# DLRM tower: last macro reordered, first macro's ids spread by TensorE, first tile's indices in their own transfer

### What is the reference?

```python
e = stack([tbl_f[ids[:, f]] for f in range(27)], axis=1)      # 2048 x 27 x 128
dot = einsum('bnd,bmd->bnm', e, e)
z = dot.reshape(2048, 27 * 27)[:, lower_triangle]             # 351 pairs
h = concatenate([z, dense_ctx], axis=1)                       # 367
h = maximum(h @ W_top1 + b_top1, 0)                           # 512
h = maximum(h @ W_top2 + b_top2, 0)                           # 256
y = h @ W_top3
```

### What was edited?

Four things are edited.

- The first macro's ids come in once, as 6 rows of 512 in one transfer. VectorE casts them, and TensorE spreads each row over the partitions by a product with a broadcast column of the identity, into a bank that holds products later. ScalarE shifts the ids from there.
- The tables are loaded in one row behind it; the last two use other places on their way. Look-up (0, 4) goes behind the turning of tile 0.
- The index transfer is cut in two: the columns of the first tile, and the rest.
- In the last macro the products of each tile are one piece. Layer 3 of macro 5 goes ahead of the look-up, the products of tile 14 ahead of layer 1 of macro 6, the turned features of tile 14 ahead of layer 2, and the tail's layer-1 and layer-2 units are dealt out anew, on other banks.

```diff
-    EARLY = NGR - 1
-    looks = [(m, g) for m in range(MACROS) for g in range(NGR) if g < EARLY or m not in GATHER_ALL]
+    EARLY = 4
+    looks = [(m, g) for m in range(MACROS) for g in range(NGR) if g < NGR - 1 or m not in GATHER_ALL]
...
-        PLACE = [0, 1, 2, 3, 4, 5, 6, 0, 4, 6, 5]
+        PLACE = [0, 1, 2, 3, 4, 5, 6, 0, 1, 3, 2]
...
+        first_ids = feats_t[0:NGR, 0:2, :].bitcast(i32).rearrange("p c b -> p (c b)")
+        first_ids_f = feats[:, :, :].rearrange("p h i -> p (h i)")[0:NGR, 0:2 * MACRO]
...
-        tail_banks = [[mlp[1], mlp[0], mlp[0], mlp[1]], [look[0], look[1], look[2], look[3]]]
+        last_turned = [look[use_of["turn", TILES - 1, g] % BANKS] for g in range(TG)]
+        tail_banks = [[mlp[1], last_turned[1], mlp[0], mlp[1]],
+                      [last_turned[2], last_turned[3], last_turned[0], last_turned[2]]]
...
-            for g in range(EARLY):
-                load_ids(0, g)
-                load_table(2 * g)
-                load_table(2 * g + 1)
-            load_table(NO - 1)
-            load_ids(0, EARLY)
+            sp.dma_start(first_ids, ids_t.rearrange("m f b -> (m f b)")[0:NGR * 2 * MACRO].rearrange("(g i) -> g i", g=NGR)
+                         ).then_inc(first_ids_in, 16)
+            for k in range(NO):
+                load_table(k)
...
-            pool.wait_ge(index_in, 16)
+            pool.wait_ge(first_index_in, 16)
             for use, (t, g) in enumerate(turns):
                 r = use % RING
+                if (t, g) == (1, 0):
+                    pool.wait_ge(index_in, 16)
...
+            def spread_ids(g):
+
+                if g >= 2:
+                    pe.wait_ge(ids_shifted, g - 1)
+                nc.tensor.matmul(prod[:, g % 2, :], ident[0:NGR, g:g + 1].broadcast_to([NGR, P]), first_ids_f,
+                                 start=True, stop=True).then_inc(ids_spread, 1)
...
             def macro(m):
                 turn_rows(2 * m)
-                if m > 0:
-                    look_up(m, 4)
+                if m == LAST:
+                    layer3(m - 2)
+                look_up(m, 4)
                 if (m, 5) in look_no:
                     look_up(m, 5)
-                if m > 1:
+                if 1 < m < LAST:
                     layer3(m - 2)
...
-                if m > 0:
-                    layer1(m - 1, 2 * m if m == LAST else None)
+                if m == LAST:
+                    products(2 * m, 0, QUADS)
+                if m > 0:
+                    layer1(m - 1)
                 turn_rows(2 * m + 1, 0, None if m < LAST else TG - 1)
+                if m == LAST:
+                    turn_tail(0)
                 if m > 0:
                     layer2(m - 1)
...
+            pe.wait_ge(first_ids_cast, 1)
+            spread_ids(0)
+            spread_ids(1)
             for g in range(EARLY):
                 look_up(0, g)
+                spread_ids(g + 2)
             for m in range(MACROS):
                 macro(m)
-            turn_rows(TILES - 1, TG - 1)
-            turn_tail(0)
-            layer1_tail(0, TILES - 1)
+            turn_rows(TILES - 1, TG - 1, TG)
+            layer1_tail(0, 0, 2)
+            turn_rows(TILES - 1, TG)
             layer3(LAST - 1)
-            layer2_tail(0)
+            products(TILES - 1, 0, QUADS)
+            layer1_tail(0, 2)
             turn_tail(1)
+            layer2_tail(0, 0, 1)
             layer1_tail(1)
+            layer2_tail(0, 1)
+            layer2_tail(1)
             layer3_tail(0)
-            layer2_tail(1)
             layer3_tail(1)
...
-                ids = id_rows[use % 2][0:ROWS_P, 0:n * MACRO].rearrange("p (a b) -> p a b", b=PIECE)
+                ids = id_rows[use % 2][:, :] if m > 0 else prod[:, g % 2, :]
+                ids = ids[0:ROWS_P, 0:n * MACRO].rearrange("p (a b) -> p a b", b=PIECE)
...
-            act.dma_start(index[:, :], index_t).then_inc(index_in, 16)
+            act.dma_start(index[:, 0:NG], index_t[:, 0:NG]).then_inc(first_index_in, 16)
+            act.dma_start(index[:, NG:], index_t[:, NG:]).then_inc(index_in, 16)
...
             relu1_tail(0)
+            relu1_tail(1)
             relu2_tail(0)
-            relu1_tail(1)
             relu2_tail(1)
...
+            dve.wait_ge(first_ids_in, 16)
+            nc.vector.tensor_copy(first_ids_f, first_ids).then_inc(first_ids_cast, 1)
             dve.wait_ge(consts_made, N_CONSTS)
```

More of the change, by code:

```diff
@@ L119, in build @@
             bank_uses += [("turn", 2 * m + h, g) for g in range(len(row_groups(2 * m + h)))]
-            after = [(m, 4)] * (m > 0) + [(m, 5), (m + 1, 0), (m + 1, 1)] if h == 0 else [(m + 1, 2), (m + 1, 3)]
+            after = [(m, 4), (m, 5), (m + 1, 0), (m + 1, 1)] if h == 0 else [(m + 1, 2), (m + 1, 3)]
             bank_uses += [("look", *x) for x in after if x in look_no]
@@ L153, in build @@
         y_row = sb("y_row", [1, MACRO])
-        places = [emb[2][:, :, :, :].rearrange("p q s f -> p (q s f)")[:, i * 1024:(i + 1) * 1024] for i in range(3)]
+        places = [emb[2][:, :, :, :].rearrange("p q s f -> p (q s f)")[:, i * 1024:] for i in range(3)]
         places += [byj[:, :, :, :].rearrange("p h j i -> p (h j i)"), h1[:, :, :].rearrange("p n b -> p (n b)"),
                    w1_sb[:, :, :].rearrange("p c n -> p (c n)"), w2_sb[:, :, :].rearrange("p c n -> p (c n)")]
-        PLACE = [0, 1, 2, 3, 4, 5, 6, 0, 4, 6, 5]
+        PLACE = [0, 1, 2, 3, 4, 5, 6, 0, 1, 3, 2]
         coming = [places[PLACE[k]][0:ROWS_P, 0:CHUNKS[k] * DIM].rearrange("p (c d) -> p c d", c=CHUNKS[k])
                   for k in range(NO)]
+        first_ids = feats_t[0:NGR, 0:2, :].bitcast(i32).rearrange("p c b -> p (c b)")
+        first_ids_f = feats[:, :, :].rearrange("p h i -> p (h i)")[0:NGR, 0:2 * MACRO]
         look = [ctx.enter_context(nc.psum_tensor(f"look{i}", [P, BANK], f32)) for i in range(BANKS)]
@@ L175, in build @@
         lo_made = sem("lo_made")
+        first_index_in = sem("first_index_in")
         index_in = sem("index_in")
         rows_in = [sem(f"rows_in{r}") for r in range(RING)]
+        first_ids_in = sem("first_ids_in")
+        first_ids_cast = sem("first_ids_cast")
+        ids_spread = sem("ids_spread")
         ids_in = [sem(f"ids_in{s}") for s in range(2)]
@@ L213, in load_ids @@
                 use = look_no[m, g]
-                if use >= 2:
+                if use >= NGR + 2:
                     sp.wait_ge(ids_shifted, use - 1)
@@ L337, in products @@
                         pe.wait_ge(blocks_turned, t)
+                    else:
+                        pe.wait_ge(ids_shifted, NGR)
                 e = emb[t % SLOTS]
@@ L377, in turn_feats, with layer1 @@
                 last.then_inc(turned_full, 1)
-            def layer1(u, t=None):
+            def layer1(u):
                 pe.wait_ge(turned_read, u * 2 + 2)
@@ L388, in layer1 @@
                         last.then_inc(l1_full, 1)
-                    if t is not None:
-                        products(t, n * QUADS // N1, (n + 1) * QUADS // N1)
             def layer2(u):
@@ L404, in turn_tail @@
                 pe.wait_ge(pairs_packed, LAST + h + 1)
+                if h == 0:
+                    pe.wait_ge(l1_read, LAST * 2)
                 for c in range(KC):
@@ L407, in turn_tail, with layer1_tail, layer2_tail @@
                 last.then_inc(turned_full, 1)
[L409 to L425, removed]
+            def layer1_tail(h, first=0, last=N1):
+                if first == 0:
+                    pe.wait_ge(turned_read, LAST * 2 + h + 1)
+                    if h == 0:
+                        pe.wait_ge(dense_in, LAST * 16 + 16)
+                        pe.wait_ge(look_read, use_of["turn", TILES - 1, 1] + 1)
+                for n in range(first, last):
+                    done = layer1_units(tail_banks[h][1], n * P, n, h * P, (h + 1) * P)
+                if last == N1:
+                    done.then_inc(l1_full, 1)
+            def layer2_tail(h, first=0, last=N2):
+                if first == 0:
+                    pe.wait_ge(l1_read, LAST * 2 + h + 1)
+                    if h == 0:
+                        pe.wait_ge(l2_read, LAST)
+                for n in range(first, last):
+                    done = layer2_units(tail_banks[h][2], n * P, n, h * P, (h + 1) * P)
+                if last == N2:
+                    done.then_inc(l2_full, 1)
             def layer3_tail(h):
@@ L502, in shift_ids @@
                 use = look_no[m, g]
-                act.wait_ge(ids_in[use % 2], 16 * (use // 2 + 1))
+                if m > 0:
+                    act.wait_ge(ids_in[use % 2], 16 * ((use - NGR) // 2 + 1))
+                else:
+                    act.wait_ge(ids_spread, g + 1)
                 if use >= 2:
@@ L556, in macro @@
                 copy_turned(2 * m, 0, 3)
-                if m > 0:
+                if m == 0:
+                    round_table(NO - 1)
+                else:
                     shift_ids(m + 1, 0)
@@ L560, in macro @@
                 if m == 0:
```

(13 more changed lines are left out.)

### What does the profiler show before the change?

One profiled execution on the slowest core, in us unless ns is written; L12 is line 12 of the kernel. 1 busy time (PEld: TensorE's weight loads), 2 busy tenths in 40 slices (PEclk: granted clock), 3 DMA queues, 4 the chain that ended last, 5 costly groups with the idle time before them and its releaser, 6 DMA issues.

```text
span 375.3 us, 13585 instructions
## 1 busy us (share of the span) xinstructions
PE 340.5 (91%) x6150; PEld 310.7 (83%) x6150; DVE 245.1 (65%) x314; ACT 154.8 (41%) x294; POOL 260.8 (69%) x274
## 2 busy tenths in 40 slices
PE   0576679999999999999999999999999999979986
PEld 0566578899899998989999998999899999967765
DVE  2697289779729893779548992889357991840321
ACT  3465722543353525354344434263435435130411
POOL 3788777777777777777777777777777777777000
PEclk9999969999999999999999999999999999998999
DMA  7999627525223433233333432324323332221000
GB/s 182 242 235 239 152 80 191 142 52 142 65 64 105 105 98 76 80 81 108 74 79 88 107 111 55 87 79 111 71 79 87 107 82 58 52 56 54 11 3 0
DMA packets 18173, 36.51 MB, mean 97 GB/s; under 512 B 5740, under 2 KB 7029, under 8 KB 18116
## 3 DMA queue, kind: packets, MB, share of 16 engines
q0 software_dynamic: 8448, 17.32, 18.8%
q1 hardware_dynamic: 9268, 18.06, 18.8%
q10 hardware_dynamic: 400, 0.27, 0.3%
HBM read 35.62 MB, written 0.01 MB: 95 GB/s over the span
## 4 chain that ended last, share of the span: by engine, by line
PE 84%; DMA 9%; ACT 3%; issue 2%; DVE 1%; SPq 1%; ACTq 0%
PE look L322 22%; PE look L324 19%; PE prod L342 13%; PE mlp L355 11%; PE look L302 8%; PE mlp L361 7%; DMA emb<-in_tbl 6%; DMA id_rows<-in_ids_t 2%; PE mlp L350 2%; PE mlp L400 1%; ACT shifted L510 1%; PE look L355 1%; SPq L207 1%; ACT table_hi L488 1%; ACT emb L494 1%
## 5 line engine op out<-in xcount | busy, mean ns | idle before, releaser
L280 POOL DMA_INDIRECT rows<-in_tbl,index x264 | 259.8, 984 | 85.5 <-issue 78.4
L641 DVE TENSOR_SCALAR hot<-shifted 125x1056 fp32r<-125x1056 f32 (+3 forms) x180 | 193.1, 1113 | 75.0 <-PE look L324 66.1
L322 PE MATMUL look<-hot,table_hi 125*128 125x256 f32 x680 | 175.6, 297 | 25.9 <-DVE table_lo L628 19.0
L324 PE MATMUL look<-hot,table_lo 125*128 125x256 f32 x680 | 168.0, 285 | 0.0
L322 PEld LDWEIGHTS look<-hot,table_hi 125*128 125x128 f32 x680 | 131.0, 193 | 31.2 <-issue 20.5
L324 PEld LDWEIGHTS look<-hot,table_lo 125*128 125x128 f32 x680 | 131.4, 193 | 0.2
L510 ACT ACTIVATE shifted<-id_rows,shifts 125x512 f32<-125x512 int32 (+1 forms) x88 | 57.4, 704 | 56.9 <-DVE hot L641 47.4
L519 ACT COPY emb<-look 128x256 f32<-128x256 f32 (+1 forms) x88 | 32.9, 460 | 77.7 <-PE look L324 59.5
L342 PEld LDWEIGHTS prod<-emb 128*26 128x26 f32 x4096 | 43.8, 103 | 14.4 <-issue 3.9
L342 PE MATMUL prod<-emb 128*26 128x26 f32 x4096 | 53.0, 191 | 2.2 <-issue 1.9
L355 PE MATMUL mlp<-feats_t,w_sb 128*128 128x256 f32 (+3 forms) x192 | 43.9, 380 | 1.6 <-DVE feats_t L649 0.9
(11 more groups left out here) (48 smaller groups left out, 73.3 us busy)
## 6 DMA issues: line engine op xcount, KB each, us to landing
id_rows<-in_ids_t SPq DMA_DIRECT2D x40, 256.0 KB
rows<-in_tbl,index POOLq DMA_INDIRECT x264
emb<-in_tbl SPq DMA_DIRECT2D x4, 448.0 KB
w_sb<-in_tbl SPq DMA_DIRECT2D x3, 448.0 KB
h<-in_tbl SPq DMA_DIRECT2D x2, 448.0 KB
w_sb<-in_tbl SPq DMA_DIRECT2D x1, 560.0 KB
id_rows<-in_ids_t SPq DMA_DIRECT2D x4, 128.0 KB
w_sb<-in_w SPq DMA_DIRECT2D x2, 256.0 KB
```

Of the source, the lines that this page charges most:

```text
L280: nc.gpsimd.indirect_dma_start(out=rows[r][:, i * DIM:(i + 1) * DIM], out_offset=None, in_=tables[order[first + i]], in_offset=bass.Indire ...
L322: nc.tensor.matmul(half, table_hi[k + i][0:ROWS_P, c, :], seen, start=(c == 0 and i == 0), stop=False, skip_group_check=True)
L324: last = nc.tensor.matmul(half, table_lo[k + i][0:ROWS_P, c, :], seen, start=False, stop=(c == CHUNKS[k] - 1), skip_group_check=True)
L641: nc.vector.tensor_scalar(hot[x % HOTS][0:ROWS_P, 0:pieces * PIECE].rearrange("p (a b) -> p a b", b=PIECE), shifted[use % 2][0:ROWS_P, 0:p ...
```

### What were the times without the change?

| what | value |
|---|---|
| time, median of 3 | 379.64 us (378.56 to 382.12) |
| the profiled execution | 377.08 us, its span 375.3 us |
| TensorE matmuls (PE) | 340.5 us busy, 91% |
| TensorE weight loads (PEld) | 310.7 us, 83% |
| VectorE (DVE) | 245.1 us, 65% |
| ScalarE (ACT) | 154.8 us, 41% |
| GpSimd (POOL) | 260.8 us, 69% |
| chain that ended last | PE 84%, DMA 9%, ACT 3% |

### What was expected?

The DMA engines were taken to bound the kernel up to about 41 us, and TensorE at the end. The start's 4.5 us and the last macro's 4.5 us gave 9 us together: 371 us, range 366.5 to 376.5.

### Faster or slower?

New time over old: 0.9714, so faster.

The changed kernel takes 369.27 us, the median of four runs (368.07 to 369.99). The kernel before took 379.72 us beside it (378.56 to 382.12). The ratio is 0.9714, with a 95% interval of 0.966 to 0.9768. The profiled executions shown here took 377.08 us before, the shortest time of that kernel in this study, and 369.5 us after; their spans are 375.3 and 367.7 us.

A forecast was written before the change was run, and what follows sets the result against it.

The forecast's parts named there:

- two terms of 4.5 us each: 4.5 us from the start, where the first macro's broadcast ids go, and 4.5 us from the reordered last macro.
- 6.0 us of bytes less a loss to VectorE: At the start, 1.41 MB of id transfers at 234 GB/s save 6.0 us; VectorE nearing the tables' pace leaves 4.5 us.
- VectorE's pace: At the start, VectorE's hot tiles and table remainders come close to the tables' pace, so 4.5 us is counted.
- The step on rows: Gathers start about 3 us sooner through the cut index transfer, so that rows don't hold TensorE back later.
- The waits named, 1.39, 0.89 and 0.71 us: TensorE's last-macro waits: 1.39 us goes by earlier packing, products fill 0.89 us for copied features, 0.71 us behind turned tail filled.
- the 1.4 us for new gaps: In the last macro, new gaps in the last chain give back about 1.4 of 5.9 us gained.
- The 1.0 us counted for matmuls that get their clock: In the last macro, six matmuls after the 0.89 us wait take 1.56 us warm in place of 2.58 us.

### Why was the prediction right, and which steps of it missed?

**The direction and the time.** 371 us were forecast, with 366.5 to 376.5, and 369.27 us came. The forecast was the sum of two terms of 4.5 us each. The start gave more than its term and the reordered last macro less, so that the fit of the sum is in part luck.

**The start, main cause.** The main cause of the result is the new start, in which the first macro's ids no longer come as broadcasts. With the new order of the last macro alone the kernel had 0.9909 of its time, and with the new start added (ids, order of the tables, of one look-up and of ScalarE's work; the index still in one piece) 0.97, about 8 us of 379.7. The forecast named these ids, 1.41 MB of transfers. The step that missed is the size, 4.5 us, argued from 6.0 us of bytes less a loss to VectorE. More than bytes was freed. The last ids came at 40.8 us, and behind them in ScalarE's order stood the rounding of the last table, so that TensorE began the look-up with this table at 49.56 us, with a granted clock of 0.6 in that slice. After, it begins it at 40.31 us at the full clock, and stands 9.8 us ahead at tile 2. The gathers begin sooner too, and the 8 us hold both; no run parts them cleanly.

**What limits that gain.** The forecast named VectorE's pace as what would hold it down, and said that rows would not hold TensorE back. Of VectorE this was so in part: the chain that ended last runs through it from 20.7 to 23.6 us and from 25.9 to 28.9 us, but TensorE waits for it only ahead of the first look-up, 3.0 us for the cast ids and 4.0 us for the first table. The step on rows failed: what takes the gain back is the gathers. They follow each other with hardly a pause, from 6.92 to 346.9 us before and from 2.84 to 343.0 us after, so that their end moved by no more than their start, about 4 us. TensorE waits for rows at tiles 2 and 4, 1.59 and 2.17 us, and runs 3.5 us at 1.2 GHz after the second, and of 8.5 us ahead at tile 4 it keeps 4.2 us at tile 5. With four of the 264 gathers left out, a stream 5 us shorter, the changed kernel took 363.63 us, 5.6 us less.

**The index transfer.** The forecast had the cut transfer start the gathers about 3 us sooner. They start 4.08 us sooner, but the cut does not do it. With the cut and the old broadcasts the first gather began at 6.11 us, and with the old broadcasts and no cut at 6.62 us; with the new start and the whole index at 3.23 us, and that kernel took 367.88 us, no more than the changed one. So the index was delayed by the traffic beside it and hardly by its size. The Trainium skill's page "DMA: Bandwidth & Descriptors", section "Queues, rings and completion order", says that the two issuing engines use the same 16 DMA engines, and that a completion increment, the signal that a transfer's part on one of them is done, lands only after every earlier write of its DMA engine, whatever queue that came from. The trace agrees as far as it goes: 8 KB on a queue of its own took until 6.1 us beside the broadcast, and until 3.13 us when it was sent ahead of it. No run shows the order of single writes.

**The tail.** 4.5 us were counted for the new order of the last macro; alone it measured about 3.5 us (1.7 to 5.2), and 3.9 us by the two traces. The waits named, 1.39, 0.89 and 0.71 us, went as argued. The term that was too small is the 1.4 us for new gaps: 1.45 and 2.12 us of idle time stand in the products, 3.6 us, where the old order had 0.89 and 0.65 us. The 1.0 us counted for matmuls that get their clock was given back too: behind the gap of 2.12 us the granted clock was 0.54, and twelve matmuls took 2.74 us for 1.50. With the products of each tile cut in halves around longer matmuls, the first gap was gone and the second shrank to 1.23 us. That speaks for instructions that do not come fast enough: a tile's products are 512 short instructions, half of them weight loads. The Trainium skill's page "Runtime: NRT & Kernel Launch", section "Instruction fetch mechanics", says that instructions are refilled in blocks of 256 while the engine works, and that this stays hidden because they are issued slower than fetched. If these gaps are waits for such a refill, it was not hidden here. The fetches were not themselves changed in any run, so this cause is supported and not proved.

**What stays open.** With the old ids and the first columns of the index sent first, the times spread from 371.59 to 380.55 us; whether early gathers help the old start in some executions was not settled. In the one traced, they moved nothing: GpSimd waited 5.2 us for TensorE to free row buffers, against 1.8 us with the new order of the last macro alone. Nor were the new ids run apart from the new order of tables, look-up and ScalarE's work that came with them.

### What carries over to other kernels?

When a start-up transfer is removed, look at what stood behind it in each engine's order, not at its bytes alone; and before adding the gain up, check each stream that runs without a pause, as the gathers did here, since it becomes the limit as soon as the engine that uses it catches up with it. A small transfer that arrives late may be waiting for its neighbours: try its place among them before its size. When many short instructions are put together, look for gaps that no engine releases, and try longer work between them.

### What did the runs show of the hardware?

The first use of an 8 KB transfer came at 6.11 us when it went beside broadcasts of 256 KB, and at 3.13 us when it was sent ahead of them, while a transfer of 132 KB without the broadcasts had its first use at 3.23 us. In the first 20 us of the changed kernel, with the DMA engines 93% busy, one gather took up to 1.96 us of GpSimd's time, against 0.94 to 0.95 us for most gathers after 40 us. TensorE, idle for 2.17 us at full clock, came back at 1.2 GHz and stayed there for 3.5 us, and from tile 4 to tile 5 it took 4.3 us longer (30.1 against 25.8 us). The length of the idle time alone did not decide this: in the kernel before, TensorE waited 2.53 and 2.44 us near 33 and 39 us, and its matmuls behind those waits took 0.28 us, as at full clock.
